# One fused attention and mixture-of-experts kernel: a new order of heads and hand-over, and five half tiles of the shared FFN moved in among the experts

## The edit

The arithmetic and the number of half tiles stay. What changes:

- `F_FIRST` is 6 in place of 11, so that 21 half tiles (before 16) are strewn among the experts; 5 stay behind them. Of the first six, the first three (`F_TANH`) go by tanh and POOL as before, the others by silu and DVE like those among the experts.
- Seven of the 15 halvings (chunks 0, 1, 2, 3, 5, 9, 13) go from POOL to DVE (`fold`), each right behind the chunk's last `times_q`.
- The one-hot rows are written from 16-bit operands, with the six choices innermost; PE therefore reads `rank_hot` and `token_hot` with a step of six elements. `decode` has a fourth small instruction.
- The transposes of q for the next groups move on PE from steps 4, 8, 12 to 7, 11, 14; `scale2` on POOL one step earlier; `x2`, `stats2`, `norm2`, `softmax`, `scores` one step earlier; `transpose_xf` and `evac_xf` are split in two steps; `decode` moves behind the next step's `times_q`.
- In the hand-over `scale2` stands behind the first `hidden` on POOL, and POOL has three `hidden` in all; `logits` and `ranks` of the last group have less in front of them on PE; the last four pairs of one-hots stand together on DVE.
- The ring `ye` has 8 slots in place of 4.

```diff
-YE_R = 4
+YE_R = 8
+FOLD_BY_DVE = (0, 1, 2, 3, 5, 9, 13)
-F_FIRST = 11
+F_FIRST = 6
+F_TANH = 3
...
-        e_hot = sb("e_hot", [P, 2, TOPK, E], F16)
-        rank_hot = sb("rank_hot", [P, 2, TOPK, CAP], F16)
+        e6 = sb("e6", [P, GB, TOPK], F16)
+        rank6 = sb("rank6", [P, GB, TOPK], F16)
+        e_hot = sb("e_hot", [P, 2, E, TOPK], F16)
+        rank_hot = sb("rank_hot", [P, 2, CAP, TOPK], F16)
...
-                if n % CH == CH - 1 and n >= 2 * CH - 1:
+                if n % CH == CH - 1 and n >= 2 * CH - 1 and n // CH - 1 not in FOLD_BY_DVE:
                     half(n // CH - 1)
-                if n % H == 11 and n > H:
+                if n % H == 10 and n > H:
                     scale2(n // H - 1)
             hidden(0)
+            scale2(GROUPS - 1)
             hidden(1)
             hidden(2)
-            scale2(GROUPS - 1)
-            for i in (3, 4, 5, 6):
-                hidden(i)
-            hidden(7)
-            hidden(8)
-            hidden(9)
-            hidden(10)
...
+            def rank_onehot(t):
+                dve.tensor_tensor(rank_hot[:, t % 2, :, :], rank_no[:, :, :],
+                                  rank6[:, j, :].unsqueeze(1).to_broadcast([P, CAP, TOPK]), ALU.is_equal
+            def fold(c):
+                dve.wait_ge(y_used, CH * (c + 1))
+                part = prod_flat[:, (c % 2) * CH * LA * PAIRS:(c % 2 + 1) * CH * LA * PAIRS]
+                n = CH * LA * PAIRS // 2
+                dve.tensor_tensor(part[:, 0:n], part[:, 0:n], part[:, n:2 * n], ALU.add).then_inc(dve_half, 1)
...
-                    last = pe.matmul(TABLE, lhsT=rank_hot[:, t % 2, k, :], rhs=token_hot[:, t % 2, k, :],
+                    last = pe.matmul(TABLE, lhsT=rank_hot[:, t % 2, :, k], rhs=token_hot[:, t % 2, :, k],
...
-                if n in (4, 8, 12):
-                    transpose_q(n // 4)
+                if n in (7, 11, 14):
+                    transpose_q((n - 4) // 3)
...
             transpose_o(g)
             up(1)
             down(0)
-            table(t - 4)
-            hidden_in(1)
             table(t - 3)
             up(2)
+            hidden_in(1)
+            transpose_xf(g, 0)
+            transpose_xf(g, 1)
+            table(t - 2)
             down(1)
+            table(t - 1)
+            logits(g)
+            hidden_in(2)
+            down(2)
             up(3)
+            up(4)
+            ranks(g)
             hidden_in(3)
             down(3)
+            table(t)
+            table(t + 1)
+            table(t + 2)
+            table(t + 3)
```

More of the change, by code:

```diff
@@ L589, in between @@
                     keys_of(g - 1)
-                    decode(g - 1)
             dve.wait_ge(s_x0, 16)
@@ L611, in _ @@
                 times_q(n)
+                if n % CH == CH - 1 and n // CH in FOLD_BY_DVE:
+                    fold(n // CH)
                 between(n)
             g, t = GROUPS - 1, B - GB
+            decode(g - 1)
+            onehots(t - 4)
             gated_first(0)
-            onehots(t - 4)
             onehots(t - 3)
@@ L621, in _ @@
             gated_first(1)
+            onehots(t - 2)
             finish(0)
-            onehots(t - 2)
+            onehots(t - 1)
             gated_first(2)
             finish(1)
-            onehots(t - 1)
-            gated_first(3)
             largest(g)
-            finish(2)
             best(g)
             choose(g)
-            gated_first(4)
-            finish(3)
+            hidden(3)
+            finish(2)
             keys_of(g)
@@ L636, in _ @@
             onehots(t)
-            gated_first(5)
-            finish(4)
             onehots(t + 1)
-            gated_first(6)
-            finish(5)
             onehots(t + 2)
-            gated_first(7)
-            finish(6)
             onehots(t + 3)
-            gated_first(8)
-            finish(7)
+            hidden(4)
+            finish(3)
             dve.wait_ge(table_done, B)
@@ L651, in _ @@
             dve.scalar_tensor_tensor(slot_token[:, :], TABLE, -1.0, empty, ALU.add, ALU.add).then_inc(slot_step, 1)
-            gated_first(9)
-            finish(8)
-            gated_first(10)
-            finish(9)
-            finish(10)
+            for i in range(5, F_FIRST):
+                hidden(i)
+                finish(i - 1)
+            finish(F_FIRST - 1)
             hidden(F_FIRST)
@@ L705, in norm2, with evac_xf @@
                                    scale=rs2[:, t:t + 1]).then_inc(xf_ready, 1)
-            def evac_xf(g):
-                for pair in range(2):
-                    act.wait_ge(xf_tr, 2 * g + pair + 1)
-                    act.activation(kT[:, g, 4 * pair:4 * pair + 4, :].rearrange("p a c -> p (a c)"), TR[pair][:, :],
-                                   ACT.Copy).then_inc(xfT_ready, 1)
+            def evac_xf(g, pair):
+                act.wait_ge(xf_tr, 2 * g + pair + 1)
+                act.activation(kT[:, g, 4 * pair:4 * pair + 4, :].rearrange("p a c -> p (a c)"), TR[pair][:, :],
+                               ACT.Copy).then_inc(xfT_ready, 1)
             def softmax(g):
@@ L882, in transpose_o, with transpose_xf @@
                         last.then_inc(o_tr, 1)
-            def transpose_xf(g):
-                for j in range(GB):
+            def transpose_xf(g, pair):
+                for j in (2 * pair, 2 * pair + 1):
                     pe.wait_ge(xf_ready, GB * g + j + 1)
@@ L929, in up @@
                 routed, e = ITEMS[i]
[L930 removed]
+                if i >= 2 and i - 2 < F_TANH:
                     pe.wait_ge(us_ready, i - 1)
@@ L999, in _ @@
                         ranks(g - 1)
-                if g >= 2:
-                    if 2 <= d < 6:
-                        table(GB * (g - 2) + d - 2)
+                if g >= 2 and 2 <= d < 6:
+                    table(GB * (g - 2) + d - 2)
             g, t = GROUPS - 1, B - GB
@@ L1005, in _ @@
             sum_over_i(CHUNKS - 1)
+            table(t - 4)
             hidden_in(0)
@@ L1027, in _ @@
             down(4)
-            ranks(g)
-            up(6)
-            hidden_in(5)
-            down(5)
-            up(7)
-            table(t)
-            hidden_in(6)
-            down(6)
-            table(t + 1)
-            up(8)
-            hidden_in(7)
-            down(7)
-            table(t + 2)
-            table(t + 3)
-            up(9)
-            hidden_in(8)
-            down(8)
-            up(10)
-            hidden_in(9)
-            down(9)
-            hidden_in(10)
-            down(10)
+            for i in range(5, F_FIRST):
+                if i + 1 < F_FIRST:
+                    up(i + 1)
+                hidden_in(i)
+                down(i)
             rows_in(0)
+            up(F_FIRST)
             rows_in(1)
-            up(F_FIRST)
             for i in range(F_FIRST, len(ITEMS)):
```

151 lines of the change are left out of this document (74 added, 77 removed).

## The program it belongs to

```python
x = x + xattn(ctx, ctx, layernorm(x))      # per head h of 16, head width 8:
#   kv = outer product k_i * v_j  -> causal convolution with ssm_kernel[h] (+ D[h] * kv) -> sum over i of (.. * q_i)
n = layernorm(x)
scores = softmax(n @ gate_w.T)             # 64 experts
gate_vals, idx = top_k(scores, 6)          # token t goes to 6 experts, at most 128 tokens each, in order of t
expert e: y = silu(xe @ w1[e].T) * (xe @ w3[e].T) @ w2[e].T      # inner width 176
shared:   z = silu(n @ sw1.T) * (n @ sw3.T) @ sw2.T              # inner width 352
x = x + sum of gate * y over the token's experts + z
```

## The kernel as it stood

| | |
|---|---|
| median of 3 runs | 460.66 us (459.79 to 460.77) |
| the profiled execution | 459.03 us |
| its span, first to last instruction | 457.2 us, mean granted TensorE clock 0.937 |
| PE busy / POOL busy / DVE busy / ACT busy | 381.7 / 289.8 / 208.3 / 131.4 us |
| heads end, first fetch, last add landed | 154.8, 208.2, 443.2 us |

### Its profile

How to read it: one execution, slowest core, us unless ns; L and a number is a source line. 1 busy time by engine, 2 the same in 40 slices (tenths; PEclk the granted TensorE clock), 3 DMA queues, 4 the chain that set the end, 5 groups by cost and what they waited for, 6 DMA issues and landing times.

```text
span 457.2 us, 6504 instructions
## 1 busy us (share of the span) xinstructions
PE 381.7 (83%) x1888; PEld 296.8 (65%) x1888; DVE 208.3 (46%) x643; ACT 131.4 (29%) x398; POOL 289.8 (63%) x318
## 2 busy tenths in 40 slices
PE   1569989699789969686999989999998898999920
PEld 0558878598688846453777667666765676777720
DVE  5644476984984872551232232232322232323354
ACT  2135014104113324233333233223333222333200
POOL 6759987669758120116576777778777687887510
PEclk9969999889979996997999999999999999999975
DMA  8999971000100100102699999999989987555479
GB/s 294 374 386 302 286 201 58 1 1 1 58 1 0 60 1 1 57 1 79 161 267 279 268 235 244 234 247 263 254 234 267 254 215 172 89 93 85 57 219 344
DMA packets 45362, 75.97 MB, mean 166 GB/s; under 512 B 4912, under 2 KB 27952, under 8 KB 45200
## 3 DMA queue, kind: packets, MB, share of 16 engines
q1 hardware_dynamic: 33040, 56.68, 38.5%
q0 software_dynamic: 12288, 18.88, 22.9%
HBM read 57.81 MB, written 17.73 MB: 165 GB/s over the span
## 4 chain that ended last, share of the span: by engine, by line
DMA 25%; PE 14%; POOL 8%; issue 8%; DVE 2%; ACT 1%; SPq 0%; DVEq 0%; POOLq 0%; ACTq 0%
DMA routed_sum<-prod,slot_token 18%; PE bank L943 7%; DMA qT<-token_rows,slot_token 6%; PE bank L966 5%; POOL qT L374 4%; POOL routed_sum L384 4%; DMA kv<-routed_sum 1%; DVE prod L553 1%; PE bank L953 1%; PE bank L976 1%; SPq L269 0%; DVE kv L671 0%; ACT xn L752 0%; PE bank L924 0%; ACT token_hot L731 0%
## 5 line engine op out<-in xcount | busy, mean ns | idle before, releaser
L384 POOL DMA_INDIRECT routed_sum<-prod,slot_token x64 | 101.5, 1585 | 41.9 <-DVE prod L553 22.2
L943 PE MATMUL bank<-w_sb,xn 128*128 128x352 f32 x256 | 88.6, 469 | 0.3 <-DVE he L542 0.3
L553 DVE TENSOR_SCALAR prod<-bank,qT 128x256 f32<-128x256 f32 x64 | 31.0, 484 | 108.8 <-DMA routed_sum<-prod,slot_token 88.3
L374 POOL DMA_INDIRECT qT<-token_rows,slot_token x64 | 67.9, 1061 | 19.7 <-issue 14.5
L318 POOL TENSOR_TENSOR kv<-kT 128x256 f32<-128x256 f32 (+1 forms) x128 | 64.4, 532 | 23.5 <-PE bank L855 23.5
L428 DVE TENSOR_TENSOR prod<-bank,qT 128x128 f32<-128x128 f32 (+1 forms) x192 | 51.5, 325 | 36.1 <-PE bank L855 35.7
L746 ACT ACTIVATE ge<-bank 128x176 f32<-128x176 f32 x85 | 27.0, 318 | 139.0 <-PE bank L943 139.0
L966 PE MATMUL bank<-wb_sb,xn 96*128 96x256 f32 x256 | 65.9, 379 | 0.0
L943 PEld LDWEIGHTS bank<-w_sb,xn 128*128 128x128 f32 x256 | 49.5, 194 | 18.5 <-issue 1.5
L542 DVE TENSOR_TENSOR he<-ge,bank 128x176 f32<-128x176 f32 x85 | 28.4, 334 | 49.9 <-ACT ge L746 49.4
L966 PEld LDWEIGHTS bank<-wb_sb,xn 96*128 96x128 f32 x256 | 43.5, 190 | 3.5
(11 more groups left out here) (99 smaller groups left out, 498.4 us busy)
## 6 DMA issues: line engine op xcount, KB each, us to landing
w_sb<-in_wa SPq DMA_DIRECT2D x64, 352.0 KB, 5.3
wb_sb<-in_wb SPq DMA_DIRECT2D x64, 192.0 KB, 5.5
routed_sum<-blank SPq DMA_DIRECT2D x2, 2176.0 KB, 20.3
token_rows<-rows SPq DMA_DIRECT2D x16, 160.0 KB, 1.9
T<-in_taps SPq DMA_DIRECT2D x4, 512.0 KB, 7.0
T<-routed_sum SPq DMA_DIRECT2D x4, 512.0 KB, 5.1
X<-in_x SPq DMA_DIRECT2D x1, 1536.0 KB, 12.4
kT<-in_ctx SPq DMA_DIRECT2D x1, 1536.0 KB, 15.4
```

What stands on the lines that cost most here:

```text
L374: pool.indirect_dma_start(out=xe[:, s, :], out_offset=None, in_=xf_dram, in_offset=bass.IndirectOffsetOnAxis(ap=slot_token[:, e:e + 1], ax ...
L384: pool.indirect_dma_start(out=acc_dram[i], out_offset=bass.IndirectOffsetOnAxis(ap=slot_token[:, e:e + 1], axis=0), in_=ye[:, e % YE_R, :] ...
L553: dve.tensor_scalar(ye[:, e % YE_R, :], YE(i)[:, 0:L], xe[:, e % XR, L + e:L + e + 1], None, ALU.mult).then_inc(ye_ready, 1)
L943: last = pe.matmul(HH[i % 2][:, 0:2 * FI], lhsT=xeT[:, e % 2, k, :] if routed else xfT(e // 2, k), rhs=w_sb[:, e % WR, k * 2 * FI:(k + 1) ...
```

## A guess before measuring

Taken as bounds: PE or waits in the heads, a routing chain in the hand-over, POOL's adds among experts. Gains 20.7 + 16.9 - 2 = 35.6 off 459.03 gave 423.4, 425 as median, put at 423; 8-in-10 range 411 to 436.

## On the chip

Faster: a run takes 9.5% less time than it did.

The changed kernel takes 416.05 us (median; 415.03 to 417.64) against 460.23 us for the kernel before on the same chip, a ratio of 0.9051 [0.9009, 0.9093]. The profiled execution took 415.03 us, with a span of 412.9 (457.2 before) and a mean clock of 0.962 (0.937).

| stage | before | after | difference | forecast |
|---|---|---|---|---|
| heads, end of the last one | 154.8 | 133.5 | -21.3 | -20.7 |
| hand-over, to the first fetch | 53.4 | 35.9 | -17.5 | -16.9 |
| first fetch to last landing of an add | 235.0 | 229.2 | -5.8 | +2 |
| last landing to the end | 14.0 | 14.3 | +0.3 | 0 |

The account below looks back on a forecast made before the run.

Parts of the forecast that it names:

- Expert stage: Experts: 21 half tiles for 16 add 11.4 us of PE work, mostly hidden by POOL's adds; +2, bounds 0 and +11.4.
- The ring costed at nothing: Experts: the larger `ye` removes DVE's wait, but adds still wait for the one two back; no change in time.
- Group 0: Heads, first group: transposes of q moved to where their input is ready; 37.70 to 30 us, gain 7.7, bounds 3 and 10.
- Group 1: Heads, second group: already bound by PE, 29.90 to 29 us; gain 0.9, bounds -1 and 1.8.
- Groups 2 and 3: Heads, last two groups: waits between engines and low clock shrink, to 31.5 us each; gains 6.0 and 6.1, bounds 2 and 8.5.
- Folds beside POOL: Heads: a fold on DVE takes 1.22 us alone or 1.8 if it meets POOL; 8.5 or 12.6 us for seven.
- Hand-over: Last head to first fetch: a chain of routing steps freed of half tiles; gain 16.9 us, bounds 12 and 21.
- The table's stepped reads: Hand-over: PE reading one-hots with a six-element step costs 0, at most some 2 us more on the path.
- The larger gain: Rival, heads and hand-over: one-hots halve and the clock stays full; 415 us, chance 0.15.
- PE as the bound among the experts: Rival, experts: POOL's pace falls to 3.26 and PE at 3.28 gives the full 11.4 back; 432 us, chance 0.14.
- DVE as the bound of the heads: Rival, heads: late folds and stretched one-hots on DVE hold PE's sums; gain 10 instead of 20.7, 434 us, chance 0.12.
- Slower landings: Rival, experts: PE pulls weights sooner and adds land later, 8.2 against a median of 5.7 us; all gain lost, chance 0.03.

Follow-up runs that it names:

- third sum: Changed kernel with experts 0 to 47 adding to three DRAM sums in turn instead of two, and eight half tiles behind the experts: 411.63 us, ratio 0.8972.
- fewer weights: Kernel before without the loads of the experts' second weights from expert 16 on, so part of the result is left out: 449.55 us, ratio 0.9838.
- ring of 8: Kernel before with 8 slots in the ring `ye` in place of 4, nothing else: 458.27 us, ratio 1.0001.
- run with early transposes: Changed kernel with PE's transposes of q for groups 1 to 3 back at steps 4, 8, 12, ACT's norms and copies unmoved: 422.96 us, ratio 0.9233.
- run with spare products: Third sum version plus 3, 3 and 2 products that nothing reads, in three PE waits of the hand-over: 405.97 us, ratio 0.8836.

## Looking back

### Why the prediction was right or wrong, step by step

The forecast was 423, the measured median 416.05, at the lower edge of the forecast's own range (416 to 430). The path through four stages held, and the sign and the two large stages with it; one stage was forecast to grow and shrank, and it makes up 7.8 of the 8.7 us by which the sum (35.6) fell short of the span's 44.3.

**Expert stage, forecast +2, measured -5.8.** The step that failed is "so most of it is hidden by POOL's adds; in the last part, and by mismatch between two engines so alike, I take +2". That 21 strewn half tiles fit under POOL held: PE went from 150.56 of 161 us to 156.64 of 157.40, and the adds came sooner, not later. But I took POOL's 3.52 us as its pace in that stretch, with the 0.25 of waits in it as given. POOL's own pace is 3.26 (third sum: 153.4 us for 47), and the waits are for landings on the same sum (third sum: idle 27.1 to 14.7), stretched by the weight traffic (fewer weights: 26.6 to 17.8). They seem to move with the number of strewn half tiles: 27.1, 22.5 and 20.5 us for 18, 21 and 24. That more work on PE could shorten them was on no list of mine. Of the -5.8, 4.2 is in adds 1 to 48 and 1.3 from first fetch to add 1 (17.8 to 16.5); of the latter most is spread, as two versions of the kernel before take 16.7 (ring of 8, fewer weights). Why more strewn half tiles would shorten the waits stays open; a guess is that PE asks for weights at longer, more even distances. The kernel before, with 16 strewn, waits as much as 18 do (26.6 and 27.1), which the guess does not explain; no run set the distances by themselves.

**The ring costed at nothing.** Right in the kernel before, 1.0001 [0.9965, 1.0037]; in the change the ratios with 4 and 8 slots are not told apart.

**Group 0, forecast -7.7, measured -6.2.** The wait of 7.52 us is gone as forecast; the 30 us were 31.5. The run with early transposes has none of the gain left, with the reservation made there.

**Group 1, forecast -0.9, measured -3.7.** The step "PE is its bound", from PE busy for 28.11 of 29.90 us, failed: the same matmuls took 26.20. A product of the convolution is shown for 0.33 us, but in a row they start 0.16 apart; where PE stands, this overlap is lost and counts as busy. By the starts, PE paused for about 3.4 us in this group before, of which 1.8 show as idle, and for 0.3 after (an estimate from the usual distance of each product). Of the 3.7, 2.9 are the folds' (29.1 without them).

**Groups 2 and 3, forecast -6.0 and -6.1, measured -5.8 and -5.9.** The size came out, but in part by luck. Taking away the folds, which I counted, costs 3.0 and 2.5; but widening the one-hots' operand, to which I gave nothing here, costs 2.9 and 2.0. If the two add up, 0 and 1.4 us are left for the order of the steps, which no run changed by itself. No low clock, and the longest wait of `times_q` is 1.8 us, as the signs named had it. The heads' sum of 20.7 against 21.3 is luck too: group 0 fell 1.5 short and group 1 gave 2.8 more.

**Folds beside POOL.** I kept 1.22 and 1.8 us as ends. The seven folds took 1.22 to 1.53 us, median 1.23: the lone row. All seven met an instruction of POOL, and four of them only scales of 128x4; POOL paid more than DVE. The second step of a scale took 0.86 us beside a fold in groups 1 to 3 and 0.20 without one, and a product that started within a fold took 1.54 in place of 0.61. In each case POOL's instruction ended 0.1 to 0.5 us behind the fold. The Trainium skill, "GPSIMD Engine Reference", section 1 (Specifications), says that GpSimd contends with DVE instructions of two memory inputs for the interfaces that they share. These rows agree, and so do the one-hots below.

**Hand-over, forecast -16.9, measured -17.5.** The sum was right, by terms that were off both ways. Scales: -4.6 less 0.1 for later moments, forecast 4.0. Norm to logits: +1.2, forecast +0.4. Logits: nothing, forecast 0.5; the clock fell as before. `ranks`: -1.6, forecast 2. Keys to `slot_token`: -7.3, forecast 4.8; I had pairs at 1.15 and they lie 0.74 apart (1.6), and I had left a product and finish in the way at 0.8, which stand beside the last table. First fetch: -5.3, forecast 6.0, because POOL took 0.95 us and not 0.3 from `slot_token` to its first instruction. These terms are read from timelines; no run gives the hand-over its five half tiles back, so their share is not measured by itself.

**The table's stepped reads, costed at 0.** A table of six matmuls takes 0.70 us where it took 0.34 (rows below). The four at the end take 3.08 us, and most of it stands beside the pairs of one-hots: DVE waits 0.41 us for the last. Inside the bound of +2.

**The rivals.** The larger gain gave 415 and so came nearest in time, but of its two reasons only one held: the one-hots did shrink (0.35 and 0.55 us against 0.55 and 0.95 with one operand in 32 bits); the clock did not stay full, and the run with spare products shows that it was worth some 5 us more. The Trainium skill, "VectorE: DVE Perf Modes", section "The perf-mode tier table", gives a `tensor_tensor` on bf16 operands in SBUF twice the rate that it has on fp32 ones. The runs, with float16 operands, agree in the direction and fall short of the half: 0.64 and 0.58 of the time. PE as the bound among the experts did not come about, but three half tiles more and it decides the time (419.55). DVE as the bound of the heads did not show (28.08 of 31.70). Slower landings did not either (median 5.7 us, as before).

### What to carry to other kernels

Where an engine's pace has waits in it, find what they are for and price both the pace without them and what moves them; here the idle time ahead of one instruction accounted for every difference of a 160 us stage. A busy share from a profile can hold pauses: group 1's 28.11 us of PE were no floor for the stage. Short waits of TensorE in a serial stretch can cost more through the clock that follows than by themselves; a few products that nothing reads, cut to the size of the wait by a measured price, gave back 5 us.

### What the runs showed that was not expected

A one-hot of 0.55 us takes 2.71 us when it meets a halving on POOL, twice in the changed kernel (once in each of groups 2 and 3). DVE's and POOL's timelines in group 2:

```profile
79.27 2.71 DVE L535 TENSOR_TENSOR rank_hot<-rank_no,rank 128x768 f16<-128x768 f16 x1
```

```profile
79.16 2.41 POOL L338 TENSOR_TENSOR prod<-prod 128x1024 f32<-128x1024 f32 x1 [1.22 <-DVE prod L432]
```

It ends 0.4 us behind the halving, as if it had begun only then. This repeats: all the versions with 16-bit one-hots show 2.70 to 2.72 us at the two places, the one with an operand in 32 bits 3.10 (0.95 without a halving), and the kernel before 1.79 and 1.78 at its two meetings, one-hots that started later in the halving. Beside a fold POOL stood, and here DVE stands: in these rows the instruction that started first is done first. That moving the halving away would give the 2.2 us back was not tried.

Reading the one-hots with a step of six elements doubles a table on PE, both at a clock of 1.00. PE's timeline, in the kernel before and in the changed one, and a table of the changed hand-over at a clock of 0.50:

```profile
195.28 0.34 PE L924 MATMUL bank<-token_hot,rank_hot 128*128 128x64 f16 x6
```

```profile
77.86 0.70 PE L931 MATMUL bank<-token_hot,rank_hot 128*128 128x64 f16 x6
...
148.19 0.72 PE L931 MATMUL bank<-token_hot,rank_hot 128*128 128x64 f16 x6 [1.19 <-ACT token_hot L744]
```

With the step, the clock hardly matters: the six start some 0.09 us apart at 1.00 and at 0.50 alike. Without it they start 0.03 us apart at 1.00 and 0.05 at 0.50, where a table took 0.53 us in the kernel before (91.69).

And a result that nothing waits for in the end can be waited for at length: DVE's 75.0 us behind landings in the kernel before cost no time that the runs could show.
